# First layer's K, V and output weights kept ternary, other first transfers, expert part turned, new orders

### Which function is being tuned?

```python
def bit_quant(W):                        # layer 0: Wq, Wk, Wv, Wo
    gamma = jnp.mean(jnp.abs(W))
    return jnp.clip(jnp.round(W / (gamma + 1e-5)), -1.0, 1.0) * gamma

def moe_ffn(x, gate_w, exp_w1, exp_w2, sh_w1, sh_w2):   # layer 1, 8 experts, 2 chosen
    sh = silu(xf @ sh_w1.T) @ sh_w2.T
    logits = xf @ gate_w.T
    topk_vals, topk_idx = jax.lax.top_k(logits, 2)
    gates = scatter(softmax(topk_vals), topk_idx)        # zero elsewhere
    h = silu(einsum('nd,ehd->neh', xf, exp_w1))          # hidden 1024
    eo = einsum('neh,edh->ned', h, exp_w2)
    return sh + einsum('ned,ne->nd', eo, gates)
```

### What was edited?

In layer 0 the ternary values of the K, V and output weights are kept as they are, in one part; gamma is applied to the products. Wq is ternary too and is still scaled and split. The prologue takes the weights before x, works through them in two pairs, and GpSimd forms the reciprocal root. A step of K in layer 0 has one more ScalarE operation. In the expert part the second product has the 256 output columns on the partitions (2 groups of 128) and the 448 rows as columns; it is added up in two PSUM banks over all nine passes and turned back once at the end. The gate is multiplied into the hidden values instead, from rows that TensorE spreads over the partitions. The first pass's weights are cast in quarters, and the expert part also casts the weights of layer 2 and makes its first keys. All orders of both attention groups are new.

```diff
--- before.py
+++ after.py
...
+        self.ternary = name == "L0"
...
-    for n, (a, b) in enumerate(((0, 0), (0, 1), (1, 0))):
-        ins = pe.matmul(out, lhsT[a], rhs[b], start=first and n == 0, stop=last and n == 2)
+    pairs = [(a, b) for a, b in ((0, 0), (0, 1), (1, 0)) if a < len(lhsT) and b < len(rhs)]
+    for n, (a, b) in enumerate(pairs):
+        ins = pe.matmul(out, lhsT[a], rhs[b], start=first and n == 0, stop=last and n + 1 == len(pairs))
...
-    wide_root(dve, sg, "root_step", m["mv"][:, :, 1], m["root"], m["rs"][:, :])
...
-            return engine.scalar_tensor_tensor(tern[:, i, :, :], wq[:, i, :, :], geps[:, 0, i:i + 1], tern[:, i, :, :],
+            out = m["w"] if i == Q_ else m["wh"]
+            return engine.scalar_tensor_tensor(out[:, i, :, :], wq[:, i, :, :], geps[:, 0, i:i + 1], tern[:, i, :, :],
                                                ALU.is_gt, ALU.subtract)
-        def difference(engine, i):
-            return engine.scalar_tensor_tensor(tern[:, i, :, :], tern[:, i, :, :], gamma[:, i:i + 1], wq[:, i, :, :],
-                                               ALU.mult, ALU.subtract)
-        def quantised(engine, i):
-            return engine.tensor_tensor(wq[:, i, :, :], wq[:, i, :, :], tern[:, i, :, :], ALU.add)
...
-            sp.dma_start(m["x"][:, :, :], t["x"].rearrange("b s d -> s b d")).then_inc(sg["x_in"], 16)
             for i in W_ORDER:
                 sp.dma_start(m["w"][:, i, :, :], t["attn_w"][0][:, i, :, :]).then_inc(sg[f"w_in{i}"], 16)
-            for n in range(2):
-                load_context(sp, t, m, sg, n, n, False)
+                if i == V_:
+                    load_context(sp, t, m, sg, 0, 0, False)
+            sp.dma_start(m["x"][:, :, :], t["x"].rearrange("b s d -> s b d")).then_inc(sg["x_in"], 16)
             sp.wait_ge(*sg.at("zeros_set", 0))
             for par in range(2):
                 for c in range(C):
                     sp.dma_start(t["q_scratch"][par, 8 * c:8 * c + 8, 0], zeros[:, :]).then_inc(sg["q_zeroed"], 16)
             sp.wait_ge(*sg.at("q_zeroed", 0))
             sp.wait_ge(*sg.at("x_in", 0))
+            load_context(sp, t, m, sg, 1, 1, False)
...
+            def absolute_sum(i):
+                dve.wait_ge(*sg.at(f"w_in{i}", 0))
+                dve.tensor_reduce(absum[:, i:i + 1], wq[:, i, :, :], axis=AX.XY, op=ALU.add,
+                                  apply_absolute_value=True).then_inc(sg["absum_set"], 1)
+            def thresholds(half):
+                dve.wait_ge(*sg.at("gsum_psum", 0, half + 1))
+                dve.tensor_scalar(pair(gamma, half), m["psum"][:, half, 0:2], 1.0 / (D * D), None, ALU.mult)\
+                   .then_inc(sg["gamma_set"], 1)
+                dve.wait_ge(*sg.at("gamma_set", 0, half + 1))
+                dve.tensor_scalar(pair(geps[:, 0, :], half), pair(gamma, half), EPS, 0.5, ALU.add, ALU.mult)\
+                   .then_inc(sg["geps_set"], 1)
+                dve.tensor_scalar(pair(geps[:, 1, :], half), pair(gamma, half), EPS, -0.5, ALU.add, ALU.mult)\
+                   .then_inc(sg["geps_set"], 1)
+                dve.wait_ge(*sg.at("geps_set", 0, 2 * half + 2))
+                for i in HALVES[half]:
+                    below(dve, i).then_inc(sg["below"], 1)
+                for i in HALVES[half]:
+                    dve.wait_ge(*sg.at("below", 0, ORDINAL[i] + 1))
+                    ternary(dve, i).then_inc(sg["ternary"], 1)
+            absolute_sum(K_)
+            absolute_sum(V_)
+            absolute_sum(Q_)
+            thresholds(0)
+            absolute_sum(O_)
             for n in range(B):
                 dve.wait_ge(*sg.at("x_in", 0))
...
-            roots = iter(wide_steps(dve, sg, "root_step", m["mv"][:, :, 1], m["root"], m["rs"][:, :]))
-            for i in W_ORDER[:3]:
-                below(dve, i).then_inc(sg["below"], 1)
-                next(roots)
-            for n, i in enumerate(W_ORDER):
-                dve.wait_ge(*(sg.at("below", 0, n + 1) if i != O_ else sg.at("o_below", 0)))
-                ternary(dve, i).then_inc(sg["ternary"], 1)
-                next(roots)
-            for n, i in enumerate(W_ORDER):
-                dve.wait_ge(*sg.at("ternary", 0, n + 1))
-                difference(dve, i).then_inc(sg["quant_diff"], 1)
-                next(roots)
-            for n, i in enumerate(W_ORDER[:3]):
-                dve.wait_ge(*sg.at("quant_diff", 0, n + 1))
-                quantised(dve, i).then_inc(sg["quantised"], 1)
-                next(roots, None)
+            thresholds(1)
+            dve.tensor_scalar(gamma[:, 4:5], gamma[:, Q_:Q_ + 1], QK_SCALE, None, ALU.mult).then_inc(sg["scale_set"], 1)
+            dve.wait_ge(*sg.at("quart_set", 0))
+            at = COLS["L0g"]
+            dve.tensor_scalar(m["quart"][:, at:at + C], m["quart"][:, at:at + C], gamma[:, Q_:Q_ + 1], None, ALU.mult)\
+               .then_inc(sg["q_gain"], 1)
     sg.end_phase()
...
 ORDERS = {
     "L0": {
-        "sp": """CL0.2 FL0.1 ML0.4 ML0.5 WL0.4 QD0.0 KD0.0 CL0.3 QR0.0 QD0.1 KR0.0 ML0.6 KD0.1 CL0.8 QR0.1 ML0.7 QD0.2
...
+        "sp": """FL0.1 QD0.0 KD0.0 ML0.4 QR0.0 KR0.0 QD0.1 CL0.2 ML0.5 KD0.1 QR0.1 KR0.1 QD0.2 CL0.3 KD0.2 QR0.2 KR0.2
...
-        def W(i, c, cols=slice(0, D)):
-            return wh[:, i, c, cols], wl[:, i, c, cols]
+        def W(y, i, c, cols=slice(0, D)):
+            return [part[:, i, c, cols] for part in ((wh,) if y.ternary and i != Q_ else (wh, wl))]
...
+                    if y.ternary:
+                        if prev:
+                            act.wait_ge(*sg.after("k_lo", prev, k + 1))
+                        act.activation(kf[:, k, :], PS[:, BANK[st, k, un.g], 0:y.KP], ACT.Identity,
+                                       bias=y.bias_col(m, "bk", k), scale=m["gamma"][:, K_:K_ + 1]).then_inc(sg["k_sum"], 1)
+                        act.wait_ge(*sg.after("k_sum", un, k + 1))
+                        act.activation(kHL[:, 0, k, 0:y.KP], kf[:, k, :], ACT.Identity).then_inc(sg["k_sb"], 1)
+                        continue
...
+    per_pass = dict(h_psum=HC, h_act=HC, h_hi=HC, h_lo=HC, y_psum=C, w1_hi=1, w1_lo=1, w2_hi=1, w2_lo=1)
...
+            def high_quarter(q):
+                cut = slice(q * HID // 4, (q + 1) * HID // 4)
+                act.activation(w["w1"][0][0][:, :, cut], staged["w1"][:, :, cut], ACT.Identity)\
+                   .then_inc(sg["w1q_hi" if q < 3 else "w1_hi"], 1)
...
+            def silu(p, k):
+                act.wait_ge(*sg.at("h_psum", p, k + 1))
+                if k >= 4 or p:
+                    act.wait_ge(*sg.at("h_lo", p, k - 3))
+                act.activation(hf[:, k % 4, :], PS[:, k % 4, 0:TOK], ACT.Silu).then_inc(sg["h_act"], 1)
             for p in range(npass):
+                silu(p, 0)
+                silu(p, 1)
+                if p:
+                    act.wait_ge(*sg.at("y_psum", p - 1))
                 for k in range(HC):
-                    act.wait_ge(*sg.at("h_psum", p, k + 1))
-                    if k >= 2 or p:
-                        act.wait_ge(*sg.at("h_lo", p, k - 1))
-                    if p:
-                        act.wait_ge(*sg.at("y_psum", p - 1))
-                    for dst in (hf[:, k % 2, :], hT[0][:, k, :]):
-                        ins = act.activation(dst, PS[:, k % 4, 0:TOK], ACT.Silu)
-                    ins.then_inc(sg["h_hi"], 1)
+                    act.wait_ge(*(sg.at("h_gate", 0, (p - 1) * HC + k + 1) if p else sg.at("h_act", p, k + 1)))
+                    act.activation(hT[0][:, k, :], hf[:, k % 4, :], ACT.Identity).then_inc(sg["h_hi"], 1)
+                    if k + 2 < HC:
+                        silu(p, k + 2)
                     if p == 0 and k == 2:
                         high("w1", 1)
+                if p == 0:
+                    act.wait_ge(*sg.at("g_tpsum", 0))
+                    act.activation(gH[:, :], PS[0:E, 6, 0:TOK], ACT.Identity).then_inc(sg["g_hi"], 1)
                 if p + 2 < npass:
                     high("w1", p + 2)
                 if p + 1 < npass:
                     high("w2", p + 1)
-                if p == 0:
-                    act.wait_ge(*sg.at("gdiff", 0))
-                    act.activation(ge[:, :], gd[:, :], ACT.Exp).then_inc(sg["gexp"], 1)
...
+        @block.gpsimd
+        def _(pool):
+            pool.wait_ge(*sg.at("x_moments", 0))
+            pool.tensor_scalar(m["root"][:, 1, :], m["mv"][:, :, 1], EPS, 1.0, ALU.add, ALU.mult)\
+                .then_inc(sg["root_step"], 1)
+            pool.wait_ge(*sg.at("root_step", 0, 1))
...
-            def add_output(p, n):
-                y = PS[0:S, 4 + n % 2, 0:D]
-                dve.wait_ge(*sg.at("y_psum", p, n + 1))
-                if p == 0:
-                    dve.tensor_tensor(x[:, n, :], y, x[:, n, :], ALU.add).then_inc(sg["y_acc"], 1)
-                else:
-                    if n == 0:
-                        dve.wait_ge(*sg.at("gates_set", 0))
```

(190 more changed lines are left out.)

543 lines of the change are left out of this document (277 added, 266 removed).

### What did one profiled run look like?

How to read it: one execution, slowest core, us unless ns; L and a number is a source line. 1 busy time by engine, 2 the same in 40 slices (tenths; PEclk the granted TensorE clock), 3 DMA queues, 4 the chain that set the end, 5 groups by cost and what they waited for, 6 DMA issues and landing times. The chain is left out here.

```text
span 846.1 us, 15885 instructions; the slowest of 8 cores (835.1 to 846.1 us)
## 1 busy us (share of the span) xinstructions
PE 708.0 (84%) x5890; PEld 624.1 (74%) x5890; DVE 476.3 (56%) x1259; ACT 416.5 (49%) x848; POOL 100.2 (12%) x139
## 2 busy tenths in 40 slices
PE   0549789888697859999999997879799988799896
PEld 0547678777586659999899997758678867677776
DVE  5726646576466456655556446454556436476653
ACT  3215547443463555554555443434766366275663
POOL 4320100023020000000000002201002102220120
PEclk9978979788798959999999997758989989898899
DMA  6597653567675043143333002976601345978300
GB/s 166 181 201 169 114 97 83 131 160 161 124 161 102 2 134 144 58 118 115 80 111 124 27 1 80 219 175 134 114 2 51 83 98 132 183 134 170 77 2 23
DMA packets 87149, 93.89 MB, mean 111 GB/s; under 512 B 56488, under 2 KB 81440, under 8 KB 83616
## 3 DMA queue, kind: packets, MB, share of 16 engines
q1 hardware_dynamic: 86096, 91.87, 46.7%
q10 hardware_dynamic: 976, 1.00, 0.4%
HBM read 72.50 MB, written 20.35 MB: 110 GB/s over the span
## 5 line engine op out<-in xcount | busy, mean ns | idle before, releaser
L1397 PE MATMUL psum<-kS,qS 128*112 128x376 f32 (+1 forms) x384 | 120.4, 390 | 64.2 <-DMA qS<-q_scratch 32.9
L1397 PEld LDWEIGHTS psum<-kS,qS 128*112 128x112 f32 x384 | 65.8, 203 | 88.0 <-DMA qS<-q_scratch 35.6
L1423 PE MATMUL psum<-qS,kS 128*125 128x224 f32 (+1 forms) x448 | 95.4, 315 | 6.9 <-ACT qS L1039 2.2
L1423 PEld LDWEIGHTS psum<-qS,kS 128*125 128x125 f32 (+1 forms) x448 | 75.8, 203 | 22.3 <-ACT L2P L1026 5.9
L1176 DVE TENSOR_REDUCE L2mx<-psum 112x1 f32<-112x375 f32 x128 | 65.4, 543 | 47.3 <-PE psum L1397 46.3
L196 PE MATMUL psum<-MOEw2H,MOEhH 128*112 128x256 f32 x288 | 81.2, 282 | 4.3 <-DVE x_all L1656 4.3
L196 PE MATMUL psum<-MOEw2L,MOEhH 128*112 128x256 f32 x288 | 80.8, 281 | 0.0
L196 PE MATMUL psum<-MOEw2H,MOEhL 128*112 128x256 f32 x288 | 80.8, 281 | 0.0
L1562 ACT ACTIVATE MOEhf<-psum 128x448 f32<-128x448 f32 x72 | 39.9, 554 | 68.8 <-PE psum L196 64.5
L1026 ACT ACTIVATE L0P<-psum 125x448 f32<-125x448 f32 (+1 forms) x112 | 57.3, 543 | 33.3 <-PE psum L1429 18.0
L1026 ACT ACTIVATE L2P<-psum 125x448 f32<-125x448 f32 (+1 forms) x112 | 56.9, 544 | 20.8 <-PE psum L1423 17.4
(11 more groups left out here) (287 smaller groups left out, 1775.3 us busy)
## 6 DMA issues: line engine op xcount, KB each, us to landing
kS<-k_scratch SPq DMA_DIRECT2D x32, 376.0 KB, 7.2
w1f<-ffn_w_dram SPq DMA_DIRECT2D x9, 1024.0 KB, 8.8
w2f<-ffn_w_dram SPq DMA_DIRECT2D x9, 1024.0 KB, 4.8
qS<-q_scratch SPq DMA_DIRECT2D x48, 168.0 KB, 3.7
k_scratch<-L0kHL SPq DMA_DIRECT2D x32, 188.0 KB
kS<-k_scratch SPq DMA_DIRECT2D x32, 188.0 KB, 8.2
k_scratch<-L2kHL SPq DMA_DIRECT2D x32, 188.0 KB
attn_w<-attn_w_dram SPq DMA_DIRECT2D x5, 1024.0 KB, 5.6
```

The costliest lines, as they stand in the source:

```text
L1397: ins = pe.matmul(PS[0:S, 2 + k % 2, n * y.KP:(n + 1) * y.KP], qS[:, un.par, h // 2, h % 2, :], kS[:, un.par, h // 2, 0:y.KP], start=n == ...
L1423: ins = pe.matmul(PS[0:y.KS, k % 2, 2 * S * n:2 * S * (n + 1)], kS[:, un.par, j, kt * y.KS:(kt + 1) * y.KS], qS[:, un.par, j, :, :], start ...
```

### What were the times without the change?

| | before |
|---|---|
| median of 3 runs | 849.52 us (848.25 to 852.77) |
| the profiled execution's own time | 847.83 us |
| its span on the slowest core | 846.1 us (835.1 to 846.1 us over the cores) |
| TensorE matmul busy | 708.0 us, 84% |
| VectorE busy | 476.3 us, 56% |
| ScalarE busy | 416.5 us, 49% |
| GpSimd busy | 100.2 us, 12% |
| DMA | 93.89 MB, mean 111 GB/s |

### What happened to the run time?

The edit saved 4.4% of the run time.

| | before | after |
|---|---|---|
| median time | 849.19 us (4 runs) | 812.69 us (809.72 to 814.06, 4 runs) |
| ratio of the times, 95% interval | | 0.9558 [0.9518, 0.9598] |
| span of the profiled execution, slowest core | 846.1 us | 809.7 us |
| median span of the eight cores | 841.2 us | 802.8 us |

The kernel is 36.5 us faster; 823 us was predicted. In two of the experiments, the second product back on rows and the old orders, the profiled execution was a slow one; there the ratio, which is taken from fast executions alone, comes first, and a stretch is used only where it came out alike on nearly all cores.

What follows compares the result with a forecast made beforehand. TensorE was taken to bound the expert part, the DMA engines to limit early layer 0. Gains of 12 - 3 + 4 + 6 + 3 + 8 = 30 us, less 3 for the new orders, gave about 823 us, 804 to 842 in 8 of 10 cases.

Steps and rivals of the forecast that it cites:

- the early work around the experts: End and entry of the experts: splitting next weights and forming first keys earlier, with quartered first weights, gives about 8 us.
- Turning the second product: Expert part: 48 matmuls of 448 columns, 9.7 us, replace 96 of 256, 11.0 us; nine passes save 12 us.
- Gate matmuls: Expert part: two gate matmuls in each of eight passes add 3 us.
- dropping the wait for the addition to x: Expert part: outputs no longer wait for VectorE's addition, 7 to 9 us in all, of which 4 counted.
- The strongest way to the other side: Experts and attention: gate chain 3 us a pass behind, longer scratch waits; about 855 us; slower given 0.06.
- The shorter prologue: Before layer 0: difference, quantising, three of four weight splits and the wide root leave VectorE's chain, about 6 us.
- Fewer products in layer 0: First layer: worth 3 us at most, as DMA engines are 0.90 busy from 40 to 60 us, TensorE not half.
- The new orders can cost or give some: Attention layers: effect of the new orders open in sign; 3 us taken off the summed gain.

### Why was the prediction right in direction and short in size?

Main cause: the new orders of the attention layers are the largest part of the gain. Put alone into the kernel before they take 16 us off it (ratio 0.9812 [0.9758, 0.9865]); taken out of the kernel after they cost 23 us of its 36.5. The second part is the turned second product of the experts, 12 us; the third a shorter VectorE chain ahead of layer 0, 4.6 us where layer 0 starts. The prediction had 823 us, the time is 812.7. That it came within about 10 us is in part luck: the orders were priced about 20 us too low, and the early work around the experts about 7 us too high.

- *Turning the second product saves 12 us.* Right, in mechanism and size. With only the shape put back, 96 matmuls of 256 columns for 48 of 448, the stretch of the nine passes grew from 171.8 to 184.0 us on all cores, TensorE being full both times. The spacing decides, not the duration that a row gives: 256 columns took 0.28 us but followed each other in 0.119 on the mean, and 448 took 0.37 and followed in 0.207. The prediction's 0.115 and 0.20 were both a little low, and their difference was right. The Trainium skill, page "TensorE: Matmul & The Clock Gate", section "Back-to-back issue gap", gives columns / 2.4 + 2.5 ns for one isolated matmul, by its formula 109 and 189 ns as an estimate, and says that with a weight load for every matmul both operations set the spacing; the traces have 119 and 203 to 209 ns, a little above. The same section of the Trainium skill has about 131 ns for 512 columns in a sustained stream of such pairs; here 448 columns took more than that, so the measured spacing decides.
- *Gate matmuls cost 3 us, dropping the wait for the addition to x gives 4.* They cancel, where 1 us of gain was expected: with the old shape but both of these changes the stretch is 184.0 us, before it was 183.6. The wait was worth about the 4 us: TensorE's idle time in the stretch was 3.5 to 5.3 us a core before and 0 without it. (The page before has 4.3 us for this wait, not the 7 to 9 that the prediction read.) The gate matmuls are the term that was sized too low: each took 0.30 us to the next start and not 0.20, and 14 of them in the stretch make 4.2 us.
- *The strongest way to the other side: the gate chain falls 3 us a pass behind, and the new orders wait longer for the scratch.* Neither came: TensorE was busy 140.00 of 140 us in the steady part, and the waits for the scratch became shorter.
- *The shorter prologue gives 6 us.* The first context product of layer 0 came 8.2 us earlier, at 22.8 us for 31.0. With the difference and the quantising step of the four weights done again on VectorE it came 4.6 us later, with the old order of the first transfers no later at all (22.3 us), so the chain is the cause that was shown. The new orders alone moved it by 1.6 us; the rest, with the weight splits and the root on GpSimd in it, was not isolated.
- *Fewer products in layer 0 are worth at most 3 us, as the transfers hold it.* The size is right: with a third matmul again in each K, V and output product of that layer, 48 in all, its stretch stayed at 210.2 us, for 211.6, and the ratio was 0.9587 for 0.9558. So TensorE is not the limit there. That the transfers are was read from their busy share (0.90 from 40 to 60 us before) and not tested.
- *Splitting the next weights and forming the first keys early, and quartering the first weights, give 8 us.* This step failed. The exit, from the last second product to the first exponential of layer 2, became 6.1 us shorter, and the entry, from the normalised input to the first second product, 4.9 us longer, 1.2 us together. The 24 one-column matmuls of the biases, 5.3 us, were moved from behind the experts to ahead of the first hidden product and not saved; behind the router's 3.2 us they kept TensorE until 297.5 us, though VectorE had written the first quarter of the weights at about 288.7 and the input's last part at about 291.3. And of the exit's 6.1 us, 4.5 went when the old orders were put back, while the new orders alone in the kernel before did not shorten it (58.2 us for 56.7), so the early work pays there mostly together with them.
- *The new orders can cost or give some; 3 us taken off.* This is the step that missed, by about 20 us. The trace had the room for it: TensorE waited 44 us on the slowest core for the loads of qS and kS, the queries and keys that return from their scratch. The waits fell to 27 us after, and to 30 us with the new orders alone in the kernel before; with the old orders in the kernel after they are 36 to 46 us over the cores. In the first group's new list for the engine that issues the transfers, the scratch writes and reads of the first units stand ahead of contexts, masks and weights that are needed later. That this list is what shortens the waits is argued: no run changed it alone, and the lists of the four other engines changed with it.

How the shorter waits became time is only half settled. With the new orders alone, TensorE was busy a median of 693.6 us over the cores, before 707.7, with the same 5890 matmuls; the span fell by 14.7 us and the busy time by 14. The idle sum stayed, as other waits took the place of those for qS and kS (7.0 us for a split of layer 2 or 3, for one). The mean granted clock rose from 0.902 to 0.926 (medians of the cores). So the same matmuls ran more of the time at 2.4 GHz and less at 1.2. TensorE's long gaps became shorter: the ten longest add up to 60 to 64 us on a core before and to 50 to 57 with the new orders. The same page of the Trainium skill, section "What's actually happening", has the slow clock as the resting state that activity releases; by that rule, fewer long gaps give a faster clock, and these two runs agree. So does the kernel after with the old orders, with a clock of 0.896 and 54 to 60 us in its ten longest gaps. The kernel after itself fits less well: its ten longest gaps are the shortest of all, 39 to 44 us, but its clock is 0.918. That the gaps caused the clock is therefore argued, as no run held one of them fixed.

### What carries over to other kernels?

When TensorE waits in a trace for loads that return from a scratch, the order of the steps is a term of the sum: here new orders took about 15 us off 44 us of such waits and 16 us off the time. Price it and don't set it near zero. For a product with both operands large, compare spacings and not durations, and lay the longer free dimension along the columns. Work moved out of one gap is a gain only where the place that takes it has slack: here the entry of the experts had none.

### What did the hardware show that was not expected?

- The same matmuls in another order took 14 us less busy time (707.7 to 693.6 us, medians of the cores), at a mean granted clock of 0.926 for 0.902.
- A one-column fp32 matmul with a 128 x 128 weight load took 0.22 us (24 in 5.25 us), at both places; it is not free because it is thin. At the entry the granted clock was 0.50 meanwhile, that is 1.2 GHz, after TensorE had waited 3 us for the normalised input.
- 48 matmuls of 448 columns have 12.5% fewer columns than 96 of 256 (21,504 and 24,576) and, by their spacings of 0.207 and 0.119 us, took about 13% less time, so that a long row of matmuls without idle time behaved nearly as columns alone.
- A gate matmul, with 8 rows of weights and 448 columns, was followed by the next start after 0.30 us, where its neighbours with 128 rows took 0.207.
